# Weighed sums of two steps at every fourth tile, with four buffers of probabilities

## The chip, the cores and the metric

The kernel runs on one core of a Trainium2 chip. The metric is the device time of one execution in microseconds (us). The engines that matter are TensorE (PE, matrix products into the PSUM banks), VectorE (DVE), ScalarE (ACT), GpSimd (POOL) and SyncE (SP, which issues the DMAs). Each runs its own instructions in order and waits on semaphores for the others.

## The reference

The program is a small tower on 16 images: a token embedding, a linear attention, a routed feed-forward net, a softmax attention and, last, a causal attention with experts. The change touches the last stage alone, of which this is the part that costs:

```python
sx = einsum('bsh,ndh->bnsd', x, hl_w) + hl_b          # 16 images, 1024 tokens, 4 heads, 16 features
q = einsum('bnsd,neod->bneso', sx, wq)                # 4 experts for each head
k = einsum('bnsd,nod->bnso', sx, wk)
v = einsum('bnsd,nod->bnso', sx, wv)
scores = einsum('bnesd,bntd->bnest', q, k) * d ** 0.5 + causal
att = softmax(scores, axis=-1)
qkv = einsum('bnest,bntd->bnesd', att, v)
```

Then each token mixes its four experts with a gate, adds a residual, and goes through two layer norms, two small matrices and a gate over the heads. A head of an image has so four causal 1024 x 1024 score matrices, one for each expert, with keys and values in common.

## The kernel before

`causal_heads` handles the 64 heads (16 images x 4) one after the other, each in 24 tiles numbered p = 0 to 23 (the loop of L1752 on TensorE, L1890 on ScalarE, L2088 on VectorE, L2297 on POOL). Two tiles make a step; the first has experts 0 and 1, the second experts 2 and 3. Every engine's program is written out by hand in this order of tiles; no scheduler moves anything.

In each tile TensorE does two score products. The **key product** K(p) (`key_tile`, L1612) makes scores with keys on the partitions and up to 512 queries as columns, for the block of 128 keys that `KEY_STEPS[p // 2]` names, for the head in hand; the row of maxima is already in its operand. ScalarE takes its exponential E(p) (`probabilities`, L1806) into `probs`. The **query product** Q(p) (`query_tile`, L1589) makes scores with queries on the partitions for the head that comes next, and, on the diagonal, adds the causal mask with four short products (L1608). VectorE takes its maxima M(p) (`maximum`, L1924). POOL zeroes what lies above the diagonal of a block in `probs` (`causal`, L2161).

All score products go round a ring of three slots of two PSUM banks: K(p) takes slot 2p mod 3, Q(p) slot 2p + 1 mod 3. So K(p) must wait until M(p-2) has read the slot of Q(p-2) (L1764), and Q(p) until E(p-1) has read that of K(p-1) (L1774).

The **weighed sums** V of a step (`values`, L1623) multiply the step's probabilities of all four experts with the values: four products in four column groups of 32, added up in `ps_o` over the steps of one half of the queries. They come at every even tile, for the step two behind (L1776 to L1784). VectorE takes `ps_o` out (`outputs`, L1949) at tile 10 and at tile 2 of the next head.

At certain tiles, nearly all odd, TensorE has one **small item** more, behind all this (`SLOT_ITEMS`, `EXTRA_ITEMS`): the maxima as rows (m, tiles 1 and 19), the outputs turned into token rows (r, tiles 5 and 17), and by head the products for the next image (x, q, k, s), for v, and for the tail of the image before (fxT, f1, f2, foT, fg). An item writes the bank `ps_m`, which ScalarE or VectorE or both empty at the same tile. Each item waits until the bank's item before is read.

`probs` has three buffers, by step mod 3; ScalarE waits for the sums of the step three behind before it fills one (L1812). SyncE moves the maxima rows into the queries' operand by DMA (`head_maxima`, L1549).

Of the kernel before, what the change touches and what calls it, by code (L numbers as in the profile page):

```python
# [9 lines left out]
F32 = mybir.dt.float32  # L10
F32R = mybir.dt.float32r
# [5 lines left out]
P = 128  # L17
# [1250 lines left out]

KEY_STEPS = [(0, 0), (0, 3), (0, 1), (0, 2), (1, 0), (1, 7), (1, 1), (1, 6), (1, 2), (1, 5), (1, 3), (1, 4)]
QUERY_STEPS = [(3, 0), (0, 0), (7, 0), (1, 0), (4, 0), (2, 0), (5, 0), (4, 1), (6, 0), (5, 1), (7, 1), (6, 1)]  # L1270
# [5 lines left out]
NTILE = 2 * NSTEP  # L1276
assert len(QUERY_STEPS) == NSTEP and NTILE % 3 == 0 and NSTEP % 3 == 0

# [142 lines left out]
def causal_heads(st, ln, xn2, wx, wm, wb, v_bias, no_feature, masks, resid, out):  # L1421
# [8 lines left out]
    sees = st.sb("sees", [64, S], BF16)  # L1430
    m_rows = st.sb("m_rows", [NE, 2, 512], F32R)
    live = [st.sb(f"live{n}", [P, S], BF16) for n in range(NH)]
# [3 lines left out]
    ident_r = st.sb("ident_r", [P, P], F32R)  # L1436
    probs = st.sb("probs", [P, 3, NE, 512])
    oT = st.sb("oT", [P, 2, 512])
# [9 lines left out]
    t_half = st.sb("t_half", [P, NT * NH])  # L1448
    t_c = st.sb("t_c", [P, NT, D])
    t_sq = st.sb("t_sq", [P, NT, D])  # L1450
    fx = st.sb("fx", [P, NT, D])
    y = st.sb("y", [P, NT, D])
    fT = st.sb("fT", [64, S])
    hx = st.sb("hx", [65, S])
# [60 lines left out]
    with nc.Block() as block:  # L1515
        @block.sync
        def _(sp):
# [31 lines left out]
            def head_maxima(g, n, half):  # L1549

                wait(sp, "m_sb", 2 * g + half + 1)
                for j in range(2):
                    sp.dma_start(q_in[n][j][63:128:64, 512 * half:512 * half + 512].bitcast(F32),
                                 m_rows[2 * j:2 * j + 2, half, :].bitcast(F32)).then_inc(s[f"m_in{half}"], 16)

# [32 lines left out]
        def _(pe):  # L1588
# [34 lines left out]
            def values(g, n, step):  # L1623

                c, kb = KEY_STEPS[step]
                q0 = max(512 * c, P * kb)
                w = 512 * (c + 1) - q0
                if step in MASKED:
                    wait(pe, "s2_mask", 2 * len(MASKED) * g + 2 * MASKED.index(step) + 2)
                else:  # L1630
                    wait(pe, "s2_exp", NTILE * g + 2 * step + 2)
                if kb == 0:
                    wait(pe, "o_sb", 2 * g + c)
                for e in range(NE):
                    last = nc.tensor.matmul(ps_o[32 * e:32 * e + 32, q0 - 512 * c:512], v[:, kb, n, :],  # L1635
                                            probs[:, step % 3, e, 0:w], start=kb == 0, stop=step in (3, NSTEP - 1),
                                            tile_position=(0, 32 * e))
                last.then_inc(s["pv_mm"], 1)
# [113 lines left out]
            def body(b, first, last, prev):  # L1752
                for n in range(NH):
# [3 lines left out]
                    for p in range(NTILE):  # L1757
# [12 lines left out]
                        if more:  # L1770
# [4 lines left out]
                            query_tile(g + 1, (n + 1) % NH, p)  # L1775
                        if p % 2 == 0:  # L1776
                            if p >= 4:
                                if n == 0 and p == 4:
                                    wait(pe, "v_sb", 2 * b + 1)
                                if n == 0 and p == 14:  # L1780
                                    wait(pe, "v_sb", 2 * b + 2)
                                values(g, n, p // 2 - 2)
                            elif not (first and n == 0):
                                values(g - 1, (n - 1) % NH, NSTEP + p // 2 - 2)  # L1784
                        if p in items:
# [19 lines left out]
        def _(act):  # L1805
            def probabilities(g, p):  # L1806

                (c, kb), j, step = KEY_STEPS[p // 2], p % 2, p // 2
                w = 512 * (c + 1) - max(512 * c, P * kb)
                wait(act, "s2_mm", NTILE * g + p + 1)  # L1810
                if j == 0:
                    wait(act, "pv_mm", NSTEP * g + step - 2)  # L1812
                nc.scalar.activation(probs[:, step % 3, 2 * j:2 * j + 2, 0:w], ring[(2 * p) % 3][:, :, 0:w], ACT.Exp,  # L1813
                                     scale=float(DH) ** 0.5).then_inc(s["s2_exp"], 1)
# [14 lines left out]
            def maxima(g, half):  # L1829

                wait(act, "m_mm", 2 * g + half + 1)
                nc.scalar.copy(m_rows[:, half, :], ps_m[0:NE, :]).then_inc(s["m_sb"], 1)

# [84 lines left out]
        def _(dve):  # L1918
# [169 lines left out]
            def body(b, first, last):  # L2088
                for n in range(NH):
# [4 lines left out]
                    for p in range(NTILE):  # L2094
# [17 lines left out]
                        if n == 0 and not last:  # L2112
                            if p == 2:
                                ln.center(dve, b + 1, 0, ln.out, b=b + 1)
                            elif p == 8:
                                ln.variance(dve, b + 1, 0)
# [38 lines left out]
        def _(pool):  # L2155
# [5 lines left out]
            def causal(g, p):  # L2161

                step, j = p // 2, p % 2
                wait(pool, "s2_exp", NTILE * g + p + 1)
                block = probs[:, step % 3, 2 * j:2 * j + 2, 0:P]
                nc.gpsimd.affine_select(block, block, pattern=[[0, 2], [1, P]], base=0, channel_multiplier=-1,  # L2166
                                        compare_op=ALU.is_ge, fill=zero).then_inc(s["s2_mask"], 1)
# [308 lines left out]
```

## Time and profile before

| | before |
|---|---|
| runs, us | 3732.18, 3730.62, 3721.57; median 3730.62 |
| profiled execution, us | 3731.08 (span 3729.4) |
| TensorE busy | 3287.7 us, 88% of the span |
| VectorE busy | 2554.8 us, 69% |
| ScalarE busy | 1956.2 us, 52% |
| GpSimd busy | 1285.7 us, 34% |
| the weighed sums, L1635 | 6144 products, 668.1 us |
| the maxima, L1929 | 1536 instructions, 1448.9 us |
| the exponentials, L1813 | 1536 instructions, 1226.1 us |

The busy times are over the whole program; the stage of the change is the last and longest. The ends of matrix products are modelled and products overlap, so TensorE's busy share says less than the starts of its instructions do. An idle time ahead of an instruction, with the engine that ended it, stands in the trace's rows in square brackets.

### The profile page before, as it was taken

What the parts mean: (1) busy time and instruction counts of PE and PEld (TensorE: products, weight loads), DVE (VectorE), ACT (ScalarE), POOL (GpSimd) and SP (SyncE); (2) the same over time, 40 slices, a digit from 0 to 9 for tenths busy, and PEclk for the clock granted to TensorE, in tenths of its full rate; (3) what the DMA queues carried; (4) which work ended last, traced back from release to release, by engine and by line L of the source; (5) the groups of instructions that cost most, each with busy time, mean ns of one, the idle gap of its engine ahead of it and who ended that gap; (6) DMA issues with size and microseconds to landing.
All of it is one profiled execution on the core that took longest, in us unless ns stands there. A gap on an engine that the chain in (4) does not pass through costs nothing.

```text
span 3729.4 us, 64498 instructions
## 1 busy us (share of the span) xinstructions
PE 3287.7 (88%) x25344; PEld 1753.5 (47%) x25344; DVE 2554.8 (69%) x3984; ACT 1956.2 (52%) x2806; POOL 1285.7 (34%) x1928
## 2 busy tenths in 40 slices
PE   8967698887999948999999999999999999999994
PEld 5357544443555434444444444444444444444442
DVE  0155455555666457888788788888888888888881
ACT  0033245553444415666666566666666666666662
POOL 0022211111111122354454444445445445445445
PEclk9955599998999958999999999999999999999996
DMA  6400000000000011222221222212212222122110
GB/s 246 161 1 1 0 1 1 1 1 1 1 1 1 1 37 35 39 44 43 37 44 36 43 38 39 47 35 42 41 36 47 37 40 47 33 44 47 32 31 6
DMA packets 64280, 131.88 MB, mean 35 GB/s; under 512 B 38233, under 2 KB 38361, under 8 KB 61913
## 3 DMA queue, kind: packets, MB, share of 16 engines
q1 hardware_dynamic: 63979, 127.76, 15.8%
q8 instruction: 202, 3.31, 0.4%
q14 instruction: 99, 0.81, 0.1%
HBM read 38.51 MB, written 4.19 MB: 11 GB/s over the span
## 4 chain that ended last, share of the span: by engine, by line
PE 39%; DVE 12%; ACT 7%; issue 4%; POOL 1%; SPq 0%; DMA 0%; POOLq 0%; DVEq 0%
PE exp_ps_o L1635 12%; PE exp_ring L1619 9%; DVE exp_neg_max L1929 7%; PE exp_ring L1596 7%; ACT exp_probs L1813 5%; PE exp_ps_m L1666 3%; PE exp_ring L1608 2%; PE exp_ps_m L1650 1%; PE exp_ps_m L1722 1%; PE exp_ps_m L1688 1%; DVE exp_oT L1954 1%; PE exp_ps_m L1683 1%; ACT exp_fT L1848 1%; PE exp_ps_m L1698 1%; PE exp_ps_m L1658 1%
## 5 line engine op out<-in xcount | busy, mean ns | idle before, releaser
L1929 DVE TENSOR_REDUCE exp_neg_max<-exp_ring 128x2 f32<-128x1024 f32 (+3 forms) x1536 | 1448.9, 953 | 301.7 <-PE exp_ring L1608 194.6
L1813 ACT ACTIVATE exp_probs<-exp_ring 128x1024 f32<-128x1024 f32 (+3 forms) x1536 | 1226.1, 809 | 666.1 <-PE exp_ring L1619 657.7
L2166 POOL TENSOR_SCALAR_AFFINE_SELECT exp_probs<-exp_probs 128x256 f32<-128x256 f32 x1024 | 417.7, 409 | 1221.3 <-ACT exp_probs L1813 1216.3
L1619 PE MATMUL exp_ring<-exp_q,exp_k 64*128 64x512 f32 (+3 forms) x3072 | 718.5, 445 | 50.1 <-DVE exp_neg_max L1929 43.1
L1596 PE MATMUL exp_ring<-exp_k,exp_q 63*128 63x512 f32 (+3 forms) x3072 | 606.2, 380 | 99.0 <-ACT exp_probs L1813 73.9
L1635 PE MATMUL exp_ps_o<-exp_probs,exp_v 128*32 128x512 f32 (+3 forms) x6144 | 668.1, 507 | 3.7 <-POOL exp_probs L2166 3.0
L1619 PEld LDWEIGHTS exp_ring<-exp_q,exp_k 64*128 64x128 f32 x3072 | 306.5, 185 | 638.9 <-DVE exp_neg_max L1929 310.1
L1596 PEld LDWEIGHTS exp_ring<-exp_k,exp_q 63*128 63x128 f32 x3072 | 307.7, 190 | 201.8 <-ACT exp_probs L1813 126.8
L1608 PE MATMUL exp_ring<-exp_masks 64*128 64x128 bf16 x4096 | 309.3, 224 | 0.0
L1168 DVE TENSOR_REDUCE att_neg_max<-att_ps_s 128x1 f32<-128x1024 f32 x128 | 156.4, 1225 | 113.6 <-PE att_ps_s L1016 113.6
L1132 ACT ACTIVATE att_probs<-att_ps_s 128x1024 f32<-128x1024 f32 x128 | 131.1, 1024 | 183.7 <-PE att_ps_s L1016 183.7
L2209 POOL TENSOR_TENSOR exp_t_stat<-exp_t_stat,exp_t_half 128x8 f32<-128x8 f32 x128 | 209.3, 1641 | 2.0 <-DVE exp_t_stat L2028 2.0
L1635 PEld LDWEIGHTS exp_ps_o<-exp_probs,exp_v 128*32 128x32 f32 x6144 | 122.3, 108 | 139.7 <-issue 66.1
L1608 PEld LDWEIGHTS exp_ring<-exp_masks 64*128 64x128 bf16 x4096 | 126.7, 97 | 97.2 <-issue 55.6
L1666 PEld LDWEIGHTS exp_ps_m<-f,exp_oT 128*128 128x128 f32 x1024 | 125.8, 193 | 46.2 <-issue 46.2
L1666 PE MATMUL exp_ps_m<-f,exp_oT 128*128 128x84 f32 x1024 | 145.4, 285 | 0.9 <-DVE exp_oT L1954 0.9
L1044 PE MATMUL att_ps_o<-att_probs,att_xn 128*64 128x512 f32 x512 | 137.9, 617 | 0.1
L328 POOL TENSOR_TENSOR moe_stat<-moe_stat,neg_half 128x8 f32<-128x8 f32 x16 | 26.2, 1638 | 319.2 <-DVE moe_stat L321 319.2
L905 DVE TENSOR_TENSOR moe_h2g<-moe_h,moe_ps_b 128x512 f32<-128x512 f32 x96 | 66.0, 688 | 96.6 <-PE moe_ps_b L698 85.6
L280 DVE COPY h<-tok_ps_h 128x512 f32<-128x512 f32 x16 | 11.1, 692 | 165.4 <-PE tok_ps_h L246 165.4
L233 PE MATMUL tok_ps_e<-tok_x,tok_wt 128*64 128x512 f32 x512 | 114.3, 602 | 0.7 <-ACT tok_wt L264 0.7
L1954 DVE TENSOR_TENSOR exp_oT<-exp_ps_o,exp_live 128x512 f32<-128x512 f32 x128 | 87.8, 686 | 32.0 <-PE exp_ps_o L1635 32.0
(299 smaller groups left out, 4548.8 us busy)
## 6 DMA issues: line engine op xcount, KB each, us to landing
tok_x<-x SPq DMA_DIRECT2D x16, 2176.0 KB, 8.7
exp_q<-exp_q_hi SPq DMA_DIRECT2D x512, 64.0 KB, 2.3
exp_k<-exp_k_hi SPq DMA_DIRECT2D x128, 128.0 KB, 2.4
exp_q<-exp_q_lo SPq DMA_DIRECT2D x256, 64.0 KB, 2.3
exp_k<-exp_k_lo SPq DMA_DIRECT2D x128, 64.0 KB, 2.4
exp_live<-exp_sees SPq DMA_DIRECT2D x256, 32.0 KB, 2.0
exp_q<-exp_m_rows SPq DMA_DIRECT2D x256, 4.0 KB
out<-exp_o SPq DMA_DIRECT2D x16, 256.0 KB, 2.7
```

Source lines behind the costliest of these rows:

```text
L1044: last = nc.tensor.matmul(ps_o[D * k:D * k + D, cols], xn2[q % V4][:, t, 0, :], probs[:, t % 4, cols], start=j == 0, stop=j == PAIRS - 1, ...
L1132: nc.scalar.activation(probs[:, t % 4, :], ps_s[:, 1, :], ACT.Exp).then_inc(s2_exp.sem, 1)
L1168: nc.vector.tensor_reduce(neg_max[:, t:t + 1], ps_s[:, slot, :], axis=AX_X, op=ALU.max, negate=True).then_inc(s1_max.sem, 1)
L1596: last = nc.tensor.matmul(slot[:, e, 0:w], q_in[n][j][64 * e:64 * e + 63, P * qb:P * qb + P], k_in[n][64 * e:64 * e + 63, 512 * c:512 * c ...
L1608: last = nc.tensor.matmul(slot[:, e, cols], masks[rows, 0, part, :], masks[rows, 1, part, :], start=False, stop=part == 1)
L1619: last = nc.tensor.matmul(slot[:, e, 0:w], k_in[n][64 * e:64 * e + 64, P * kb:P * kb + P], q_in[n][j][64 * e:64 * e + 64, q0:q0 + w], star ...
L1635: last = nc.tensor.matmul(ps_o[32 * e:32 * e + 32, q0 - 512 * c:512], v[:, kb, n, :], probs[:, step % 3, e, 0:w], start=kb == 0, stop=step ...
L1666: last = nc.tensor.matmul(ps_m[:, 84 * t:84 * t + 84], oT[:, c, P * t:P * t + P], tw.fw("gate", lo=84 * n, n=84), start=True, stop=True)
L1813: nc.scalar.activation(probs[:, step % 3, 2 * j:2 * j + 2, 0:w], ring[(2 * p) % 3][:, :, 0:w], ACT.Exp, scale=float(DH) ** 0.5).then_inc(s ...
L1929: nc.vector.tensor_reduce(neg_max[:, c, 2 * j:2 * j + 2, qb], ring[(2 * p + 1) % 3][:, :, 0:w], axis=AX_X, op=ALU.max, negate=True).then_i ...
L2166: nc.gpsimd.affine_select(block, block, pattern=[[0, 2], [1, P]], base=0, channel_multiplier=-1, compare_op=ALU.is_ge, fill=zero).then_inc ...
L2209: nc.gpsimd.tensor_tensor(t_stat[:, 1, 2, cols], t_stat[:, 1, 1, cols], t_half[:, cols], ALU.pow).then_inc(s["n_root"], 1)
```

## The change

- The weighed sums of two steps stand together, at tiles 2, 6, 10, 14, 18 and 22, in place of one step at every even tile. At tile p = 6 and later they are of the steps p/2 - 3 and p/2 - 2, at tile 2 of the last two steps of the head before.
- `probs` has four buffers, by step mod 4, and ScalarE waits for the sums of the step four behind.
- Steps 9 and 10 of `KEY_STEPS` change places, (1, 3) before (1, 5), so that the two last steps read only the upper half of the values (the new assertion), the lower half being overwritten from tile 0 of the next image on.
- Memory is freed for the fourth buffer: `t_c` and `t_sq` of the tail's norms become the tiles that the layer norm of the next image uses (with one new wait on VectorE, at tile 2 of an image's first head), and `m_rows` becomes rows 64 to 67 of a tile whose rows 0 to 63 are `fT`.

```diff
-KEY_STEPS = [(0, 0), (0, 3), (0, 1), (0, 2), (1, 0), (1, 7), (1, 1), (1, 6), (1, 2), (1, 5), (1, 3), (1, 4)]
+KEY_STEPS = [(0, 0), (0, 3), (0, 1), (0, 2), (1, 0), (1, 7), (1, 1), (1, 6), (1, 2), (1, 3), (1, 5), (1, 4)]
...
-    probs = st.sb("probs", [P, 3, NE, 512])
+    probs = st.sb("probs", [P, 4, NE, 512])
...
-    t_c = st.sb("t_c", [P, NT, D])
-    t_sq = st.sb("t_sq", [P, NT, D])
+    t_c, t_sq = ln.xc[0], ln.sq[0]
...
-    fT = st.sb("fT", [64, S])
+    f_m = st.sb("f_m", [64 + NE, S])
+    fT, m_rows = f_m[0:64, :], f_m[64:64 + NE, :].rearrange("p (a f) -> p a f", f=512)
...
-                                            probs[:, step % 3, e, 0:w], start=kb == 0, stop=step in (3, NSTEP - 1),
+                                            probs[:, step % 4, e, 0:w], start=kb == 0, stop=step in (3, NSTEP - 1),
...
-                        if p % 2 == 0:
-                            if p >= 4:
-                                if n == 0 and p == 4:
+                        if p % 4 == 2:
+                            if p >= 6:
+                                if n == 0 and p == 6:
                                     wait(pe, "v_sb", 2 * b + 1)
                                 if n == 0 and p == 14:
                                     wait(pe, "v_sb", 2 * b + 2)
+                                values(g, n, p // 2 - 3)
                                 values(g, n, p // 2 - 2)
                             elif not (first and n == 0):
-                                values(g - 1, (n - 1) % NH, NSTEP + p // 2 - 2)
+                                values(g - 1, (n - 1) % NH, NSTEP - 2)
+                                values(g - 1, (n - 1) % NH, NSTEP - 1)
...
                 if j == 0:
-                    wait(act, "pv_mm", NSTEP * g + step - 2)
+                    wait(act, "pv_mm", NSTEP * g + step - 3)
...
                             if p == 2:
+                                wait(dve, "n_out", 2 * b - 2)
                                 ln.center(dve, b + 1, 0, ln.out, b=b + 1)
```

The order on TensorE in a second head, from the weighed sums of tile 14 to the r item of tile 17, before. L1619 is a key product, L1596 a query product, L1608 its causal products, L1635 weighed sums, L1650 the projection of the item k at tile 15, L1666 the item r.

```order
L1635 MATMUL exp_ps_o<-exp_probs,exp_v 32x128 x4
L1619 MATMUL exp_ring<-exp_q,exp_k 128x256 x2
L1596 MATMUL exp_ring<-exp_k,exp_q 128x128 x2
L1608 MATMUL exp_ring<-exp_masks 128x128 x4
L1650 MATMUL exp_ps_m<-exp_xs,exp_wx 128x512 x2
L1619 MATMUL exp_ring<-exp_q,exp_k 128x512 x2
L1596 MATMUL exp_ring<-exp_k,exp_q 128x512 x2
L1635 MATMUL exp_ps_o<-exp_probs,exp_v 32x512 x4
L1619 MATMUL exp_ring<-exp_q,exp_k 128x512 x2
L1596 MATMUL exp_ring<-exp_k,exp_q 128x512 x2
L1666 MATMUL exp_ps_m<-f,exp_oT 128x84 x4
```

The same stretch in the changed kernel, from the second weighed sums back one more:

```order
L1635 MATMUL exp_ps_o<-exp_probs,exp_v 32x512 x4
L1635 MATMUL exp_ps_o<-exp_probs,exp_v 32x128 x4
L1619 MATMUL exp_ring<-exp_q,exp_k 128x256 x2
L1596 MATMUL exp_ring<-exp_k,exp_q 128x128 x2
L1608 MATMUL exp_ring<-exp_masks 128x128 x4
L1650 MATMUL exp_ps_m<-exp_xs,exp_wx 128x512 x2
L1619 MATMUL exp_ring<-exp_q,exp_k 128x512 x2
L1596 MATMUL exp_ring<-exp_k,exp_q 128x512 x2
L1619 MATMUL exp_ring<-exp_q,exp_k 128x512 x2
L1596 MATMUL exp_ring<-exp_k,exp_q 128x512 x2
L1666 MATMUL exp_ps_m<-f,exp_oT 128x84 x4
```

Tile 16 has lost its weighed sums, which come at tile 18; tile 14 has two, step 4 ahead of step 5. Nothing stands any more between the query product of tile 16 and the key product of tile 17.

The start of an image's first head on TensorE, tile 0 to the weighed sums of tile 2, before (L1722 is the item v, L1658 the item m):

```order
L1619 MATMUL exp_ring<-exp_q,exp_k 128x512 x2
L1596 MATMUL exp_ring<-exp_k,exp_q 128x512 x2
L1608 MATMUL exp_ring<-exp_masks 128x128 x4
L1635 MATMUL exp_ps_o<-exp_probs,exp_v 32x512 x4
L1722 MATMUL exp_ps_m<-exp_wx,exp_xs 128x128 x8
L1619 MATMUL exp_ring<-exp_q,exp_k 128x512 x2
L1596 MATMUL exp_ring<-exp_k,exp_q 128x512 x2
L1608 MATMUL exp_ring<-exp_masks 128x128 x4
L1658 MATMUL exp_ps_m<-exp_ident_r,exp_m_cols 4x128 x4
L1619 MATMUL exp_ring<-exp_q,exp_k 128x128 x2
L1596 MATMUL exp_ring<-exp_k,exp_q 128x128 x2
L1608 MATMUL exp_ring<-exp_masks 128x128 x4
```

And in the changed kernel:

```order
L1619 MATMUL exp_ring<-exp_q,exp_k 128x512 x2
L1596 MATMUL exp_ring<-exp_k,exp_q 128x512 x2
L1608 MATMUL exp_ring<-exp_masks 128x128 x4
L1722 MATMUL exp_ps_m<-exp_wx,exp_xs 128x128 x8
L1619 MATMUL exp_ring<-exp_q,exp_k 128x512 x2
L1596 MATMUL exp_ring<-exp_k,exp_q 128x512 x2
L1608 MATMUL exp_ring<-exp_masks 128x128 x4
L1658 MATMUL exp_ps_m<-exp_ident_r,exp_m_cols 4x128 x4
L1619 MATMUL exp_ring<-exp_q,exp_k 128x128 x2
L1596 MATMUL exp_ring<-exp_k,exp_q 128x128 x2
L1608 MATMUL exp_ring<-exp_masks 128x128 x4
L1635 MATMUL exp_ps_o<-exp_probs,exp_v 32x384 x4
```

The item v of tile 0 now follows the query product directly, and the sums of step 10, 384 columns wide by the exchange, wait until tile 2, where those of step 11 follow them.

## Rows read from the trace of the kernel before

**Rows 1.** Page, part 4: shares of the chain that ended last, by line.
```profile
PE exp_ps_o L1635 12%; PE exp_ring L1619 9%; DVE exp_neg_max L1929 7%; PE exp_ring L1596 7%; ACT exp_probs L1813 5%; PE exp_ps_m L1666 3%; PE exp_ring L1608 2%; PE exp_ps_m L1650 1%; PE exp_ps_m L1722 1%; PE exp_ps_m L1688 1%; DVE exp_oT L1954 1%; PE exp_ps_m L1683 1%; ACT exp_fT L1848 1%; PE exp_ps_m L1698 1%; PE exp_ps_m L1658 1%
```
**Rows 2.** Windows: PE, PEld, DVE, ACT, POOL busy us; granted clock; DMA.
```profile
2000.00:2500.00 500.00, 469.00 (x4225) 235.25 (x4221) 416.26 (x613) 322.74 (x466) 229.62 (x379) 0.98 0.22 40
```
**Rows 3.** Line L1813: duration in ns (min/median/max), first and last start.
```profile
L1813 ACT ACTIVATE exp_probs<-exp_ring x1536: 364/912/1043, 1408.3 to 3660.8; 128x1024 f32<-128x1024 f32 x192
```
**Rows 4.** Timeline of TensorE, tiles 20 to 23: start, us, instruction.
```profile
2571.73 0.50 PE L1596 MATMUL exp_ring<-exp_k,exp_q 63*128 63x512 f32 x2
2572.07 0.29 PE L1608 MATMUL exp_ring<-exp_masks 64*128 64x128 bf16 x4
2572.29 1.06 PE L1635 MATMUL exp_ps_o<-exp_probs,exp_v 128*32 128x512 f32 x8
2573.28 0.50 PE L1619 MATMUL exp_ring<-exp_q,exp_k 64*128 64x512 f32 x2
...
2573.86 0.29 PE L1608 MATMUL exp_ring<-exp_masks 64*128 64x128 bf16 x4
2573.96 0.47 PE L1619 MATMUL exp_ring<-exp_q,exp_k 64*128 64x512 f32 x2
2574.91 0.45 PE L1596 MATMUL exp_ring<-exp_k,exp_q 63*128 63x384 f32 x2 [0.47 <-ACT exp_probs L1813]
...
2575.41 0.85 PE L1635 MATMUL exp_ps_o<-exp_probs,exp_v 128*32 128x384 f32 x8
2576.19 0.50 PE L1619 MATMUL exp_ring<-exp_q,exp_k 64*128 64x512 f32 x2
```
**Rows 5.** Timeline of ScalarE and VectorE beside it.
```profile
2573.83 1.94 ACT L1813 ACTIVATE exp_probs<-exp_ring 128x1024 f32<-128x1024 f32 x2 [0.78 <-PE exp_ring L1619]
2576.74 1.02 ACT L1813 ACTIVATE exp_probs<-exp_ring 128x1024 f32<-128x1024 f32 x1 [0.97 <-PE exp_ring L1619]
...
2572.41 1.23 DVE L1929 TENSOR_REDUCE exp_neg_max<-exp_ring 128x2 f32<-128x1024 f32 x1 [0.49 <-PE exp_ring L1608]
```
**Rows 6.** Groups by line and form, 1500 to 3500 us: busy us, mean ns.
```profile
L1813 ACT ACTIVATE exp_probs<-exp_ring 128x1024 f32<-128x1024 f32 x678 | 688.2, 1022 | 312.6 <-PE exp_ring L1619 307.7
L1813 ACT ACTIVATE exp_probs<-exp_ring 128x768 f32<-128x768 f32 x226 | 183.1, 812 | 71.9 <-PE exp_ring L1619 70.0
L1813 ACT ACTIVATE exp_probs<-exp_ring 128x512 f32<-128x512 f32 x225 | 132.9, 598 | 87.0 <-PE exp_ring L1619 87.0
L1722 PE MATMUL exp_ps_m<-exp_wx,exp_xs 128*128 128x128 f32 x224 | 31.0, 281 | 0.0
```
**Rows 7.** Timelines of TensorE, ScalarE, VectorE, second head, tiles 15 to 18.
```profile
2456.68 0.39 PE L1619 MATMUL exp_ring<-exp_q,exp_k 64*128 64x256 f32 x2 [0.47 <-DVE exp_neg_max L1929]
2456.91 0.23 PE L1596 MATMUL exp_ring<-exp_k,exp_q 63*128 63x128 f32 x2
...
2457.34 0.74 PE L1650 MATMUL exp_ps_m<-exp_xs,exp_wx 128*128 128x512 f32 x2
...
2458.34 0.40 PE L1596 MATMUL exp_ring<-exp_k,exp_q 63*128 63x512 f32 x2
2458.67 1.07 PE L1635 MATMUL exp_ps_o<-exp_probs,exp_v 128*32 128x512 f32 x8
...
2460.34 1.12 PE L1666 MATMUL exp_ps_m<-f,exp_oT 128*128 128x84 f32 x8
2461.39 0.44 PE L1619 MATMUL exp_ring<-exp_q,exp_k 64*128 64x384 f32 x2
...
2458.11 0.69 ACT L1822 ACTIVATE exp_k_hi<-exp_ps_m,exp_wb 128x512 fp32r<-128x512 f32 x1 [0.41 <-PE exp_ps_m L1650]
2458.70 1.01 ACT L1813 ACTIVATE exp_probs<-exp_ring 128x1024 f32<-128x1024 f32 x1
...
2455.41 1.22 DVE L1929 TENSOR_REDUCE exp_neg_max<-exp_ring 128x2 f32<-128x1024 f32 x1
...
2459.60 1.22 DVE L1929 TENSOR_REDUCE exp_neg_max<-exp_ring 128x2 f32<-128x1024 f32 x1
```

More of the change, by code:

```diff
@@ L1276 @@
 NTILE = 2 * NSTEP
-assert len(QUERY_STEPS) == NSTEP and NTILE % 3 == 0 and NSTEP % 3 == 0
+assert len(QUERY_STEPS) == NSTEP and NTILE % 3 == 0 and NSTEP % 4 == 0
+assert all(kb >= NT // 2 for c, kb in KEY_STEPS[-2:])
 SLOT_ITEMS = {1: ("m", 1), 5: ("r", 1), 17: ("r", 0), 19: ("m", 0)}
@@ L1430, in causal_heads @@
     sees = st.sb("sees", [64, S], BF16)
-    m_rows = st.sb("m_rows", [NE, 2, 512], F32R)
     live = [st.sb(f"live{n}", [P, S], BF16) for n in range(NH)]
@@ L1553, in head_maxima @@
                     sp.dma_start(q_in[n][j][63:128:64, 512 * half:512 * half + 512].bitcast(F32),
-                                 m_rows[2 * j:2 * j + 2, half, :].bitcast(F32)).then_inc(s[f"m_in{half}"], 16)
+                                 m_rows[2 * j:2 * j + 2, half, :]).then_inc(s[f"m_in{half}"], 16)
             def results(b):
@@ L1811, in probabilities @@
                 if j == 0:
-                    wait(act, "pv_mm", NSTEP * g + step - 2)
-                nc.scalar.activation(probs[:, step % 3, 2 * j:2 * j + 2, 0:w], ring[(2 * p) % 3][:, :, 0:w], ACT.Exp,
+                    wait(act, "pv_mm", NSTEP * g + step - 3)
+                nc.scalar.activation(probs[:, step % 4, 2 * j:2 * j + 2, 0:w], ring[(2 * p) % 3][:, :, 0:w], ACT.Exp,
                                      scale=float(DH) ** 0.5).then_inc(s["s2_exp"], 1)
@@ L1831, in maxima @@
                 wait(act, "m_mm", 2 * g + half + 1)
-                nc.scalar.copy(m_rows[:, half, :], ps_m[0:NE, :]).then_inc(s["m_sb"], 1)
+                nc.scalar.copy(m_rows[:, half, :].bitcast(F32R), ps_m[0:NE, :]).then_inc(s["m_sb"], 1)
             def token_rows(g, n, c):
@@ L2164, in causal @@
                 wait(pool, "s2_exp", NTILE * g + p + 1)
-                block = probs[:, step % 3, 2 * j:2 * j + 2, 0:P]
+                block = probs[:, step % 4, 2 * j:2 * j + 2, 0:P]
                 nc.gpsimd.affine_select(block, block, pattern=[[0, 2], [1, P]], base=0, channel_multiplier=-1,
```

## The prediction

> **What bounds the kernel now.** I read the chain of waits first. Its costliest line is the weighed sums, L1635 with 12%, then the key products, the maxima, the query products and the exponentials [rows 1]: the end is set by a chain that passes from engine to engine. The stage's windows say the same: in 500 us TensorE is busy for 469, VectorE for 416, ScalarE for 323, with a granted clock of 0.98, that is, mostly at 2.4 GHz [rows 2]. The 1536 exponentials start from 1408.3 to 3660.8 us, so a tile takes 2252.5/1535 = 1.467 us, a pair of tiles 2.93 and a head of 24 tiles 35.2 [rows 3]. This stage is 2250 of 3730 us, and the only one the change touches.
>
> Then the timeline, to see which chain it is. I write K, Q, E, M and V for the key product, query product, exponential, maxima and weighed sum of a tile. In rows 4 and 5 the reader is to see one turn: E of tile 21 starts at 2573.83 and runs 1.02 (512 columns of two experts, 128x1024 in the rows), Q of tile 22 starts at 2574.91, 0.06 behind its end; V at 2575.41, 0.50 later; K of tile 23 at 2576.19, 0.78 later; E of tile 23 at 2576.74, 0.55 later. So a pair costs
>
> E + 0.06 + 0.50 + V + 0.55,
>
> here 2.91 with a V of 384 columns and 3.10 with one of 512 (0.99) [rows 4, 5, 6], beside the 2.93 that a pair takes on average. Q stands ahead of V in TensorE's order, and waits for the exponential of the odd tile; V, whose inputs are old, waits behind it. The maxima are not on this turn: the ring gives K(p) the slot of Q(p-2), and M(p-2) is done by then.
>
> **What the change replaces.** V now stands at every fourth tile, two steps long; call that tile B. The turn B+1 to B+4 begins as before: K(B+1), 0.55, E(B+1), 0.06, Q(B+2). From there the old order had 0.50 to V, V, 0.55, E(B+3), 0.06, Q(B+4). The new one has no V there, but TensorE still can't go on: K(B+4) needs the slot of Q(B+2), so it waits for M(B+2). That is 0.68 from Q to M, 1.23 for M (always 512 wide at this tile), 0.05 from M to K (2456.63 to 2456.68), 0.33 to Q(B+4) [rows 4, 5, 7]. The exponentials are the other way round the ring, E(B+2) + E(B+3) + 0.06 = 2.10 against 2.35, so the maxima come last.
>
> - Old piece without V: 0.50 + 0.55 + 1.02 + 0.06 = 2.13. New: 0.68 + 1.23 + 0.05 + 0.33 = 2.29. Without the causal products both lose some 0.17.
> - V itself is moved, not removed. Widths of 512 and 384 take 0.99 and 0.78, so 0.21 for 128 columns and 0.15 that doesn't depend on the width [rows 4]. Joined to another V at most that 0.15 goes, at least nothing; I take 0.10, as the second step's weights must still come in.
> - A turn of four tiles is so 2.29 - 0.10 - 2.13 = 0.06 us longer; where the old E(B+3) was 384 wide (0.81, one turn of six) 0.27. In four turns K(B+4) is only 128 or 256 wide, and Q follows it after 0.23 or less (2456.68 to 2456.91 [rows 7]): 0.10 back each. Per head: 5 x 0.06 + 0.27 - 4 x 0.10 = +0.17.
> - The exchange of steps 9 and 10 puts an E of 512 for one of 384 at tile 19, on the turn: +0.21. Its V and its K move along with it and add up to the same.
>
> A clean head is therefore no shorter: +0.38. **The double sum takes a wait out of two tiles and puts a longer chain, over VectorE, in its place.**
>
> **The small items.** Every image has products for projections, transposes and outputs at odd tiles; the result goes through ps_m to ScalarE and often VectorE. Rows 7 show such an item, k at tile 15 of the second head: K(15) starts at 2456.68, the projection at 2457.34, ScalarE's k_hi at 2458.11, E(16) only at 2458.70, and M(16) at 2459.60, 2.92 after K(15). TensorE doesn't care today: Q(16) goes out at 2458.34 and V(16) runs from 2458.67 for about a us while the other engines do the item. From the parts above Q(16) without an item would start 0.55 + 0.60 + 0.06 = 1.21 after K(15) (E of 256 columns: 0.60 [rows 6]), with it 1.66: today the item costs 0.45. After the change tile 16 is B+2, and M(B+2) is on the turn. Without an item it would start 1.21 + 0.51 = 1.72 after K(15), with it 2.92: 1.20. Net cost 0.7 to 0.75; I take 0.7.
>
> - On third tiles (3, 7, 11, 15, 19, 23) an image has five items that pass over both engines (x twice, q and k in the second head, q in the third): 5 x 0.7 = 3.5. Five more pass over one of the two (v, fxT, f1, the live mask of hx, s); they fit partly beside E and M, and I take 0.2 each: 1.0. Both ends: nothing, if TensorE's new waiting time swallows them; 1.2 each, if today's cost was nothing.
> - The v product at tile 0 takes 31.0 us over 28 = 1.1 [rows 6]. Today it follows V and is on the turn; afterwards tile 0 has no V, and M(0) (0.68 + 1.23) covers it: -1.0 an image.
> - So 3.5 an image, 0.88 a head.
> - The outputs r at tiles 5 and 17 hold TensorE for 1.05 (2460.34 to 2461.39 [rows 7]) between Q(B+3) and K(B+4). At tile 17, counted from the end of E(15): Q(17) at 1.08, r at 1.41, K(18) at 2.46, where the maxima would let it go at 1.85 (Q at 0.06, 0.51 to M, 1.23, 0.05): 0.61. Today K(17) to Q(18) is 1.99 against 1.63 by the exponential: 0.36. At tile 5 (E of 384) 0.40 and 0.57. Together +0.1 to +0.3; I take 0.2.
>
> **At nothing.** ScalarE's wait for a probability buffer now names step s-4, whose V stands at least two tiles ahead, in the block before: nothing queues behind it. VectorE's new wait at tile 2 is for an increment of tile 12 of the head before, 14 tiles or 20 us old; behind it would stand the centring and M(3). The shared tiles keep copy and DMA sizes. POOL's last two masked steps are neighbours now, tiles 20 to 23, and their V stands at tile 2, two tiles after. If one of these covers failed, it would be by some tenths once a head or an image.
>
> **Sum.** 0.38 + 0.88 + 0.2 = 1.46 us a head, x 64 = 93 us. The profiled execution took 3731.1 us (span 3729.4), the median of the runs is 3730.6: **3824 us**, 2.5% slower. With the items at nothing, v still gained: 0.38 + 0.1 - 0.25 = 0.23 a head, 3746. With the five long items at 1.2, the others at 0.7 and no gain from v: 0.38 + 0.3 + 9.5/4 = 3.05 a head, 3926.
>
> **Rivals.**
> 1. *TensorE's own time decides, and changes of form go: faster.* Six changes into V and out of it a head fall away. The price: 0.15 at the join, and at the entry V starts 0.22 after the causal products (2572.07 to 2572.29) where K starts 0.10 after them (2573.86 to 2573.96) [rows 4], so 0.27 a pair, 383 pairs, 103 us: 3628; with half of it, 3680. For it speaks TensorE's 94% in rows 2; against it that busy time is modelled from pipelined products, and that TensorE stood idle for 0.47 ahead of Q(22), for ScalarE [rows 4]. It decides if TensorE doesn't wait at B+3 and B+4. The Trainium skill (TensorEngine Tiling (Array Packing), Key Properties) says that a change of tiling mode drains the array, and this change halves the switches; the 0.15 that is left at no width agrees that a switch costs. The same page of the Trainium skill, section PSUM Bottleneck, speaks the other way: tiling speeds TensorE up but not the engines that empty its banks, and these may then bind. By the first rule the sum would be rival 1, by the second the forecast; the turn in rows 4 and 5 is the second's.
> 2. *No change.* Items hide in TensorE's new waiting time, the join gives all of its 0.15, r stays as covered as today: 0.38 - 0.25 - 0.3 + 0.1 = about 0: 3731.
> 3. *VectorE runs dry.* It is busy for 83% of the stage [rows 2], and more in the second head. A V of 1.9 us instead of 0.99 is longer than the M or two that wait for it; if every block leaves it idle 0.4 us with no slack to catch up, that is 6 x 0.4 = 2.4 a head on top of the sum's clean part (0.38): 2.8, 178 us, 3909.
>
> **How the numbers follow.** Forecast 0.62, its own range 3746 to 3885. Rival 3: 0.10. Rival 2: 0.10. Rival 1, whole or in part: 0.18. The runs differ by 0.3%, about what can be told from no change. Faster 0.18; same 0.09; slower 0.73. The range that leaves two in ten out runs from 3715, into rival 1's small end, to 3900.
>
> **What would show it.** In the profile after: K at tiles 6, 10, 14, 18, 22 and 2 waits for VectorE's maxima (L1929) where today it waits little there; L1929's share of the chain rises and L1635's falls. ScalarE's idle time ahead of E(B+1) grows to some 2 us, three E stand close together. The third heads' and second heads' items at tiles 3, 7, 11 and 15 delay M(B+2); fourth heads, nearly free of them, stay within half a us. The gap between two V of a block would be near 0. I am wrong in the main if K(B+4) doesn't wait for M(B+2), or if M(16) of a second head is late and the next V isn't.

## The result and the profile after

| | before | after |
|---|---|---|
| runs, us | 3721.57 to 3741.12, four runs; median 3731.40 | 3900.58 to 3918.53, four runs; median 3910.11 |
| ratio to before, 95% interval | 1 | 1.0478 [1.0441, 1.0516] |
| profiled execution, us | 3731.08 (span 3729.4) | 3907.20 (span 3905.5) |
| first to last start of the exponentials, us | 2252.5 | 2433.1 |

The changed kernel is 4.8% slower; 3824 had been forecast, 3900 was the upper end. The exponentials say where: from the first to the last they take 180.6 us more, the whole execution 176.1. I call this length the stage below. It is the fairest measure between runs, as the earlier stages, which no kernel here touches, end at times that differ by some 30 us.

The page of the kernel after: busy time of each engine, the granted clock in 40 slices, and the chain by lines (before: [rows 1]).

```profile
PE 3324.9 (85%) x25344; PEld 1830.3 (47%) x25344; DVE 2556.1 (65%) x3984; ACT 1974.1 (51%) x2806; POOL 1279.5 (33%) x1928
PEclk9955699989999679999999998999999999999996
PE exp_ps_o L1635 15%; ACT exp_probs L1815 8%; PE exp_ring L1619 7%; DVE exp_neg_max L1931 6%; PE exp_ring L1596 6%; PE exp_ps_m L1666 4%; PE exp_ring L1608 3%; PE exp_ps_m L1650 2%; PE exp_ps_m L1688 1%; DVE exp_oT L1956 1%; ACT exp_f_m L1834 1%; PE exp_ps_m L1698 1%; PE exp_ps_m L1683 1%; ACT exp_f_m L1850 1%; PE exp_ps_m L1707 1%
```

The exponentials of the kernel after by their line, with the first and the last start (before: [rows 3]):

```profile
L1815 ACT ACTIVATE exp_probs<-exp_ring x1536: 363/916/1057, 1403.8 to 3836.9; 128x1024 f32<-128x1024 f32 x192
```

No engine does more work: the exponentials and maxima are as many and as long, yet TensorE's busy time is 37 us above before, with two fewer changes of form in every four tiles. In the chain the weighed sums rose from 12% to 15% and the exponentials from 5% to 8%; the maxima fell from 7% to 6%. The prediction had asked for the opposite.

The clock's tenths in the page are too coarse for what matters: a row of nines. A window over the stage has it in hundredths. Columns: PE, PEld, DVE, ACT, POOL busy us (instructions), granted clock, DMA. First the kernel before, then the kernel after.

```profile
1500.00:3600.00 2100.00, 1965.94 (x17834) 986.93 (x17826) 1747.03 (x2582) 1353.86 (x1949) 969.12 (x1606) 0.98 0.22 40
```

```profile
1500.00:3600.00 2100.00, 1853.85 (x16441) 981.29 (x16442) 1617.29 (x2386) 1266.18 (x1801) 888.14 (x1483) 0.94 0.20 37
```

The clock has two levels, 1.2 and 2.4 GHz. A mean of 0.94 is 12% of the time at the lower one, 252 of these 2100 us; 0.98 is 84. The clock's records, unrounded, have 242 us after and 65 before, and over the whole stage 285 and 80. If TensorE sets the pace there, 205 us more at half speed lose 102 us, over half of the 181. This is an estimate; the experiments test it.

The waits of the score products in the same window: engine, tile and line, whom it waits for, us in total, times, longest us. Kernel before:

```profile
PEld exp_ring L1619 <- DVE exp_neg_max L1929: 292.7, 455, 1.7
PEld exp_ring L1596 <- ACT exp_probs L1813: 118.3, 290, 1.1
PE exp_ring L1596 <- ACT exp_probs L1813: 68.8, 158, 0.8
PE exp_ring L1619 <- DVE exp_neg_max L1929: 41.3, 160, 0.8
```

Kernel after:

```profile
PEld exp_ring L1596 <- ACT exp_probs L1815: 261.8, 432, 1.7
PEld exp_ring L1619 <- DVE exp_neg_max L1931: 247.6, 433, 1.2
PE exp_ring L1596 <- ACT exp_probs L1815: 153.3, 317, 1.3
PE exp_ring L1619 <- DVE exp_neg_max L1931: 70.4, 192, 0.7
```

PEld is the loading of weights, which overlaps the products; so its waits aren't all lost time, and the two queues' waits aren't to be added up. In the products (PE), Q's waits for E rose from 68.8 to 153.3 us, and K's waits for M, which the prediction made the new bound, from 41.3 to 70.4. In the loads, Q's waits more than doubled and K's fell. VectorE has more idle time, not less: it is busy for 1617 of 2100 us where it was for 1747.

One turn of a third head, tiles 19 to 22, at full clock shows why. TensorE of the kernel after (start, us, instruction; in brackets the idle time before it):

```profile
2583.59 1.50 PE L1635 MATMUL exp_ps_o<-exp_probs,exp_v 128*32 128x512 f32 x16
2585.01 0.50 PE L1619 MATMUL exp_ring<-exp_q,exp_k 64*128 64x512 f32 x2
...
2586.63 0.51 PE L1596 MATMUL exp_ring<-exp_k,exp_q 63*128 63x512 f32 x2 [0.17 <-ACT exp_probs L1815]
...
2588.07 0.50 PE L1596 MATMUL exp_ring<-exp_k,exp_q 63*128 63x512 f32 x2 [0.57 <-ACT exp_probs L1815]
2588.62 0.74 PE L1650 MATMUL exp_ps_m<-exp_xs,exp_wx 128*128 128x512 f32 x2
2589.29 0.50 PE L1619 MATMUL exp_ring<-exp_q,exp_k 64*128 64x512 f32 x2
2589.63 0.35 PE L1596 MATMUL exp_ring<-exp_k,exp_q 63*128 63x384 f32 x2
2590.03 1.92 PE L1635 MATMUL exp_ps_o<-exp_probs,exp_v 128*32 128x512 f32 x16
2591.89 0.49 PE L1619 MATMUL exp_ring<-exp_q,exp_k 64*128 64x512 f32 x2
```

ScalarE and VectorE beside it:

```profile
2585.55 1.02 ACT L1815 ACTIVATE exp_probs<-exp_ring 128x1024 f32<-128x1024 f32 x1 [1.08 <-PE exp_ring L1619]
2586.60 0.57 ACT L1834 CAST exp_f_m<-exp_ps_m 4x512 fp32r<-4x512 f32 x1
2587.20 1.51 ACT L1815 ACTIVATE exp_probs<-exp_ring 128x768 f32<-128x768 f32 x2
2587.31 1.23 DVE L1931 TENSOR_REDUCE exp_neg_max<-exp_ring 128x2 f32<-128x1024 f32 x1 [0.70 <-PE exp_ring L1608]
```

B is tile 18 here. E(19) ends at 2586.57. The m item of tile 19 then holds ScalarE for 0.57, so E(20) only starts at 2587.20. Q(21) starts behind it at 2588.07, the q item of tile 21 at 2588.62, and K(22) behind both at 2589.29. M(20) was done at 2588.54, 0.75 before K(22). This turn runs over both exponentials and over what TensorE has queued behind Q(21), not over the maxima.

Where no item stands behind Q(B+3), it is otherwise. Tiles 13 and 14 of the fourth head after this one:

```profile
2609.49 0.50 PE L1596 MATMUL exp_ring<-exp_k,exp_q 63*128 63x512 f32 x2
2610.28 0.38 PE L1619 MATMUL exp_ring<-exp_q,exp_k 64*128 64x256 f32 x2 [0.29 <-DVE exp_neg_max L1931]
```

Here K(B+4) waits for M(B+2), as forecast. An image has 24 such turns. In most images K(B+4) starts within 0.1 us of the end of M(B+2) at 9 of the 24 (7 at the same tiles before), among them all five without an item behind Q(B+3). Q(B+3) starts within 0.1 us of the end of E(B+2) at 21 of the 24 (2 before).

The two sums of a block do stand without a gap. With 512 columns each they take 1.86 (2590.03 to 2591.89), against 2 x 0.99 apart [rows 4]; with 512 and 256 they take 1.42, against 0.99 + 0.57 (0.99 less twice 0.21 for 128 columns). The join saves 0.12 to 0.14.

### The profile page after: what moved, and what is told of

Read it like the earlier page. It is cut to its first block, busy times and chain, and to the rows that moved or that the text cites. A ratio compares the mean times of both kernels' runs of the same rounds, so it can differ in the third digit from the quotient of the medians.

```text
span 3905.5 us, 64494 instructions
## 1 busy us (share of the span) xinstructions
PE 3324.9 (85%) x25344; PEld 1830.3 (47%) x25344; DVE 2556.1 (65%) x3984; ACT 1974.1 (51%) x2806; POOL 1279.5 (33%) x1928
## 4 chain that ended last, share of the span: by engine, by line
PE 41%; DVE 10%; ACT 9%; issue 4%; POOL 1%; SPq 0%; DMA 0%; POOLq 0%; DVEq 0%
PE exp_ps_o L1635 15%; ACT exp_probs L1815 8%; PE exp_ring L1619 7%; DVE exp_neg_max L1931 6%; PE exp_ring L1596 6%; PE exp_ps_m L1666 4%; PE exp_ring L1608 3%; PE exp_ps_m L1650 2%; PE exp_ps_m L1688 1%; DVE exp_oT L1956 1%; ACT exp_f_m L1834 1%; PE exp_ps_m L1698 1%; PE exp_ps_m L1683 1%; ACT exp_f_m L1850 1%; PE exp_ps_m L1707 1%
## 5 line engine op out<-in xcount | busy, mean ns | idle before, releaser
L1596 PE MATMUL exp_ring<-exp_k,exp_q 63*128 63x512 f32 (+3 forms) x3072 | 643.1, 400 | 201.6 <-ACT exp_probs L1815 175.0
L1619 PE MATMUL exp_ring<-exp_q,exp_k 64*128 64x512 f32 (+3 forms) x3072 | 719.2, 442 | 83.0 <-DVE exp_neg_max L1931 78.6
L1635 PE MATMUL exp_ps_o<-exp_probs,exp_v 128*32 128x512 f32 (+3 forms) x6144 | 636.8, 536 | 3.0 <-POOL exp_probs L2169 3.0
L1619 PEld LDWEIGHTS exp_ring<-exp_q,exp_k 64*128 64x128 f32 x3072 | 318.5, 191 | 425.7 <-DVE exp_neg_max L1931 282.0
L1596 PEld LDWEIGHTS exp_ring<-exp_k,exp_q 63*128 63x128 f32 x3072 | 316.9, 194 | 380.5 <-ACT exp_probs L1815 302.7
L1608 PE MATMUL exp_ring<-exp_masks 64*128 64x128 bf16 x4096 | 324.6, 231 | 0.0
L1635 PEld LDWEIGHTS exp_ps_o<-exp_probs,exp_v 128*32 128x32 f32 x6144 | 169.1, 115 | 288.8 <-issue 221.5
L1608 PEld LDWEIGHTS exp_ring<-exp_masks 64*128 64x128 bf16 x4096 | 131.8, 100 | 108.1 <-issue 75.7
L1666 PE MATMUL exp_ps_m<-f,exp_oT 128*128 128x84 f32 x1024 | 151.8, 294 | 0.9 <-DVE exp_oT L1956 0.9
L1666 PEld LDWEIGHTS exp_ps_m<-f,exp_oT 128*128 128x128 f32 x1024 | 131.3, 201 | 34.4 <-issue 30.4
```

The costliest lines, as they stand in the source:

```text
L1596: last = nc.tensor.matmul(slot[:, e, 0:w], q_in[n][j][64 * e:64 * e + 63, P * qb:P * qb + P], k_in[n][64 * e:64 * e + 63, 512 * c:512 * c ...
L1608: last = nc.tensor.matmul(slot[:, e, cols], masks[rows, 0, part, :], masks[rows, 1, part, :], start=False, stop=part == 1)
L1619: last = nc.tensor.matmul(slot[:, e, 0:w], k_in[n][64 * e:64 * e + 64, P * kb:P * kb + P], q_in[n][j][64 * e:64 * e + 64, q0:q0 + w], star ...
L1666: last = nc.tensor.matmul(ps_m[:, 84 * t:84 * t + 84], oT[:, c, P * t:P * t + P], tw.fw("gate", lo=84 * n, n=84), start=True, stop=True)
```

## The experiments

Three causes are told apart: the chain over the maxima, as predicted; a chain over ScalarE's exponentials and the items; and TensorE's clock. Ratios are to runs of the kernel before on the same chip, with 95% intervals.

### The old place of the sums, all else changed (e1_sides)

```diff
-                        if p % 4 == 2:
+                        if p % 2 == 0:
...
-                                values(g, n, p // 2 - 3)
                                 values(g, n, p // 2 - 2)
...
```

> The changed kernel with the weighed sums back at every even tile, one step each; four buffers, the exchange of steps 9 and 10, the shared tiles and the new wait stay. Theory A (the place of the sums is the cause: a longer turn by the forecast's sum, plus TensorE's clock, which the changed kernel gets at 0.94 of full speed in the stage against 0.98): 3720 to 3760, the exchange costing at most 0.21 x 64 = 13 us. Rival C (the side edits carry the loss): near 3910.

Measured: 1.0061 [1.0029, 1.0093], clock 0.98 in the stage. Four buffers, shared tiles, new waits and the exchange of steps together cost 0.6%; the place of the weighed sums costs the other 4.2 points, and the clock falls to 0.94 with it alone.

### The exchange of steps 9 and 10 alone, in the kernel before (e11_swap)

```diff
-KEY_STEPS = [..., (1, 2), (1, 5), (1, 3), (1, 4)]
+KEY_STEPS = [..., (1, 2), (1, 3), (1, 5), (1, 4)]
```

> The kernel before with steps 9 and 10 of the keys exchanged, nothing else. The kernel with all side edits stood 0.6% above the kernel before; if the exchange carries that (an exponential of 512 in place of 384 columns ahead of tile 20), it shows here: 15 to 25 us more. If the buffers, the shared tiles or the new wait do: within 8 us of the kernel before.

Measured: 1.0054 [1.0032, 1.0076]; the stage is 29.6 us longer, with 124 us of it at 1.2 GHz where the kernel before has 80. That is all of e1_sides' 0.6%. So the buffers, the shared tiles and the waits cost nothing that can be measured, as forecast; the exchange, forecast at 0.21 a head or 13 us, costs 20 to 30, in part by the clock.

### Items one tile later (e3_moved)

```diff
-EXTRA_ITEMS = {(0, 0): ("v", 0), (0, 3): ("v", 1), (1, 3): ("x", 0), (1, 7): ("x", 1), ...
+EXTRA_ITEMS = {(0, 0): ("v", 0), (0, 4): ("v", 1), (1, 4): ("x", 0), (1, 8): ("x", 1), ...
```

The items at tiles 3, 7, 11 and 15 (v, x twice, q, k, fxT, f1 and q) go to 4, 8, 12 and 16.

> The changed kernel with the small items of tiles 3, 7, 11 and 15 (v, x, q, k, fxT, f1) one tile later, behind the query product whose maxima the forecast put on the turn. If items ahead of M(B+2) cost what the forecast took (0.7 and 0.2): 3.5 to 4 us an image less, and with it some of the time at 1.2 GHz: 3800 to 3860. Rival: items cost the same wherever they stand, 3890 to 3930.

Measured: 1.0571 [1.0513, 1.0629], clock 0.94. Nothing is gained, and by the medians nearly a point is lost; the 50 to 110 us less that had been expected didn't come. Standing ahead of M(B+2) is so not what makes the items cost; one tile later they still take time of TensorE and ScalarE in the same turn.

### Half of the maxima at tiles 4m (e4_m_half) and half of the exponentials there (e5_e_half)

Tiles 4m are the tiles B+2. The first kernel takes the maxima there over half of the columns, the second the exponentials; the other half is left out (in the second, `probs` is zeroed once at the start).

```diff
                 wait(dve, "s1_mm", NTILE * g + p + 1)
+                w = w // 2 if p % 4 == 0 else w
                 nc.vector.tensor_reduce(neg_max[:, c, 2 * j:2 * j + 2, qb], ring[(2 * p + 1) % 3][:, :, 0:w],
```

```diff
+                w = w // 2 if p % 4 == 0 else w
                 nc.scalar.activation(probs[:, step % 4, 2 * j:2 * j + 2, 0:w], ring[(2 * p) % 3][:, :, 0:w], ACT.Exp,
```

> The changed kernel, with the maxima of tiles 0 mod 4 taken over half of their columns (work left out). If K(B+4) waits for M(B+2), as the forecast has it, each turn of four tiles gets shorter by 0.25 until the exponentials bind: 6 x 0.25 x 64 = 96 us, 3800 to 3830. Rival: the exponentials and the item between Q(B+3) and K(B+4) bind already: 3870 to 3910.

> The changed kernel with the exponentials of tiles 0 mod 4 taken over half of their columns (work left out). If the turn runs over E(B+1), E(B+2), Q(B+3) and not over M(B+2), as half the maxima gave nothing in heads without long items, half of E(B+2) takes 0.3 to 0.5 off most turns until the maxima bind: 64 x 6 x 0.2 to 0.4 = 75 to 150 us, 3750 to 3830. If the forecast's M(B+2) binds: 3880 to 3910.

Measured: half of M 1.0396 [1.0333, 1.0459], half of E 1.0201 [1.0155, 1.0247]. The same window of the kernel with half of M, then of the one with half of E:

```profile
1500.00:3600.00 2100.00, 1855.74 (x16640) 986.44 (x16642) 1478.19 (x2412) 1273.15 (x1818) 891.53 (x1497) 0.95 0.20 38
```

```profile
1500.00:3600.00 2100.00, 1872.51 (x17068) 997.31 (x17064) 1668.62 (x2478) 1191.36 (x1871) 912.79 (x1532) 0.96 0.21 39
```

VectorE lost 139 us of work in this window and the kernel gained 0.8 of a point, with an interval that still meets that of the kernel after; ScalarE lost 75 us and the kernel gained 2.8 points. So most turns run over E(B+2), and few over M(B+2) alone. With half of M, K's waits for M in the products fell from 70 to 39 us, but Q's for E rose from 153 to 185: the time went to the other path. With half of E, Q's fell to 99, and K's rose to 107: the maxima stand close behind. The clock rose by 0.01 with half of M and by 0.02 with half of E, so neither gain is the chain's alone.

### Key products three times at tiles 4m and 4m+1 (e2_hold)

The product is repeated into the same slot with the same operands, at tiles where TensorE would wait; each repeat writes the same scores again.

```diff
-                for e in range(2):
+                for e in [0, 1] * (3 if p % 4 < 2 else 1):
```

> The changed kernel with each key product of tiles 0 and 1 mod 4 done three times into the same slot, so that TensorE works where it would wait. Theory A: the granted clock of the stage rises from 0.94 towards 0.98 and, of the 277 us that the stage spends at 1.2 GHz, most go at half a microsecond each: 3800 to 3860, although TensorE has 64 x 12 x 0.43 = 330 us more to do. Rival B (the longer turn is all, the clock only a sign of it): 3900 to 3950 even where the clock rises.

Measured: 1.0437 [1.0393, 1.0481], clock 1.00. The clock is held throughout, but twelve fillers a head also delay what stands behind them, and the time is that of the kernel after within the intervals. Theory A's 3800 to 3860 didn't come; 3908 is where rival B had put it. But the run doesn't part the clock's gain from the filler's price, so by itself it decides nothing.

### The same filler at four places where the clock falls (e9_hold_four), and at four others (e10_hold_else)

In the stage of after the clock falls 49 times, 47 of them at four places: tile 14 of the first heads, 5 and 13 or 14 of the third and 20 to 22 of the fourth. In the kernel before it falls 15 times. One fall of after, in the windows of after (same columns):

```profile
2566.00:2573.00 7.00, 6.18 (x53) 3.81 (x53) 6.21 (x9) 4.16 (x6) 0.82 (x2) 0.96 0.32 56
2573.00:2580.00 7.00, 7.00 (x46) 4.33 (x46) 2.93 (x7) 1.43 (x3) 1.23 (x3) 0.55 0.00 0
```

and in the timeline of TensorE: the sums of an earlier block, the waits ahead of the fall, and the sums in it:

```profile
2535.65 1.28 PE L1635 MATMUL exp_ps_o<-exp_probs,exp_v 128*32 128x512 f32 x16
...
2565.92 0.50 PE L1596 MATMUL exp_ring<-exp_k,exp_q 63*128 63x512 f32 x2 [0.99 <-ACT exp_probs L1815]
...
2570.58 0.50 PE L1619 MATMUL exp_ring<-exp_q,exp_k 64*128 64x512 f32 x2 [0.44 <-DVE exp_neg_max L1931]
...
2571.80 1.73 PE L1688 MATMUL exp_ps_m<-f,exp_hx 65*128 65x64 f32 x10 [0.37 <-DVE exp_hx L2035]
...
2575.59 2.36 PE L1635 MATMUL exp_ps_o<-exp_probs,exp_v 128*32 128x512 f32 x16
2577.89 0.58 PE L1619 MATMUL exp_ring<-exp_q,exp_k 64*128 64x256 f32 x2
```

Ahead of the fall TensorE waits three times, for 1.80 us in all. The sums of 512 and 128 columns then take 2.36, which took 1.28 at full clock. The engines behind TensorE are then idle for most of the time: VectorE is busy for 2.93 of 7 us, ScalarE for 1.43.

```diff
-                for e in range(2):
+                for e in [0, 1] * (3 if (n, p) in ((0, 12), (0, 13), (2, 4), (2, 5), (2, 12), (2, 13), (3, 20), (3, 21)) else 1):
```

The control has ((0, 4), (0, 5), (1, 4), (1, 5), (1, 12), (1, 13), (3, 4), (3, 5)) in its place.

> The changed kernel with the key products of only eight tiles of an image done three times: tiles 12, 13 of the first head, 4, 5, 12, 13 of the third and 20, 21 of the fourth, the four places at which the changed kernel's trace shows the clock fall to 1.2 GHz. Theory A (about half of the loss is the clock): the granted clock from 1500 to 3600 us rises from 0.94 to 0.98 or more, and the 252 us at 1.2 GHz in that window go at 0.45 each, less 0.3 to 0.4 a turn for the filler (4 turns x 16 images: 20 to 25 us): 80 to 100 us below the changed kernel, 3800 to 3840. Rival B (the turn is all): no gain, 3900 to 3940.

> The same filler, as much of it, at four other places: tiles 4, 5 of the first, second and fourth heads and 12, 13 of the second, where the clock doesn't fall. Theory A: the clock stays near 0.94 and the time rises by the filler's price alone, 10 to 30 us: 3915 to 3945. Rival (repeated key products help in some other way, for example by keeping the order of waits): a gain like that of the filler at the four places, below 3860.

Measured: at the falls 1.0219 [1.0172, 1.0267], elsewhere 1.0514 [1.0453, 1.0574]. Window and exponentials of the kernel with the filler at the falls:

```profile
1500.00:3600.00 2100.00, 1872.40 (x17588) 1013.05 (x17588) 1681.80 (x2482) 1315.74 (x1877) 914.48 (x1536) 0.99 0.21 39
```

```profile
L1815 ACT ACTIVATE exp_probs<-exp_ring x1536: 362/918/1058, 1437.0 to 3777.4; 128x1024 f32<-128x1024 f32 x192
```

and of the control:

```profile
1500.00:3600.00 2100.00, 1872.35 (x16778) 1008.46 (x16776) 1614.83 (x2374) 1261.76 (x1790) 878.53 (x1471) 0.94 0.20 38
```

```profile
L1815 ACT ACTIVATE exp_probs<-exp_ring x1536: 362/910/1061, 1415.6 to 3866.2; 128x1024 f32<-128x1024 f32 x192
```

As many repeated products, and opposite effects. At the falls the clock goes from 0.94 to 0.99 and the stage from 2433.1 to 2340.4, 92.7 less; elsewhere the clock stays and the stage is 2450.6, 17.5 more. This is the filler's price as far as one trace of each can tell; the intervals of the ratios, 1.0514 and 1.0478, overlap. More work on TensorE, and 2.6 points less time: the clock's cost is shown, at 93 us, or 110 if the filler costs the same in both places. The time at 1.2 GHz went from 285 us to 46, and half of these 239 is 119. The kernel before has time at 1.2 GHz too, so not all of the 93 to 110 is due to the change (e8_before_hold).

### The sums one step at a time at odd tiles (e7_v_odd)

```diff
                         key_tile(g, n, p)
+                        if p % 2 == 1:
+                            ...
+                                values(g, n, p // 2 - 2)
...
```

> The changed kernel's buffers and steps, with one step of weighed sums at every odd tile, ahead of the query product instead of behind it, so that V fills the wait for the exponential before it; outputs one tile later. From the forecast's parts the turn then runs over the maxima: 0.33 + V + 0.51 + M + 0.05 a pair, with mean V 0.78 and mean M 0.95 2.62 against 2.93 before: 3650 to 3760. If the order of Q and V is of no weight: near 3730 to 3770.

Measured: 1.0317 [1.0279, 1.0355], clock 0.98. My expectation missed. At the old clock and one step at a time, the kernel is still 3.2% slower, so the place of V in TensorE's queue has a price of its own. Here V stands between K and Q of the odd tile, so Q(p) waits for V. That this is where the time goes is argued and not shown: no run parts it.

### The filler in the kernel before (e8_before_hold)

```diff
-                for e in range(2):
+                for e in [0, 1] * (3 if (n, p) in ((0, 10), (0, 12), (0, 14), (2, 12), (2, 14), (3, 14), (3, 16)) else 1):
```

> The kernel before, with key products done three times at tiles 10, 12, 14 of the first head, 12, 14 of the third and 14, 16 of the fourth, the tiles around which its own trace shows the clock fall. Theory A: the 84 us or so that its stage spends at 1.2 GHz (0.98 of 2100 us) go, at 0.45 each, less the filler's price: 10 to 30 us below the kernel before, 3700 to 3720. If the filler lies on the turn there: no change or some 10 us more.

Measured: 3709.63 against 3736.37, 0.9921 [0.9898, 0.9944]. Its window and exponentials:

```profile
1500.00:3600.00 2100.00, 1983.46 (x18431) 1016.95 (x18430) 1757.92 (x2602) 1370.62 (x1969) 975.23 (x1618) 1.00 0.22 40
```

```profile
L1813 ACT ACTIVATE exp_probs<-exp_ring x1536: 364/912/1042, 1408.1 to 3638.7; 128x1024 f32<-128x1024 f32 x192
```

The kernel before had 65 us at 1.2 GHz in this window (84 by the rounded clock); they are gone, the stage is 21.9 us shorter, and this version beats both kernels, by 0.8% and some 5%.

Together with e9_hold_four this parts the 181 us. Holding the clock takes 92.7 us off the kernel after and 21.9 off the kernel before, so 71 of the 181 are the clock that the change lost. With the clock held in both, the change still costs 2340.4 less 2230.6, 110 us; if the 34 us that e9_hold_four still spends at 1.2 GHz beyond e8_before_hold cost half of that, 93. Both stages have fillers in them, eight tiles of an image and seven, whose price at these places no run measured.

## Why the prediction was wrong in its number

**The step that failed** is a term that the sum doesn't have: TensorE's clock. The first part reads it as 0.98 [rows 2], and everything after adds durations at 2.4 GHz. The change lowers it to 0.94. That costs 71 us of the 181, or 88 by the lower figure for the rest (e9_hold_four with its control, against e8_before_hold). The forecast of +93 had no place for it, and neither had the range: its upper end was made of dearer items and of rival 3. The rows to ask were there. Before, the clock was already not at 1, so some places fell, and the sum itself put new waiting time on TensorE at B+3 and B+4. What that does to the clock should have been a rival with a price.

**The rest of the sum was nearly right in size, in part by luck.** With the clock held in both kernels the change costs 93 to 110 us; 93 were forecast, of which 13 for the exchange, which took 20 to 30. But the parts don't fit. First to fourth heads are then longer by 1.7, 1.6, 2.7 and 1.1 us; the forecast's terms make -0.2, 3.6, 1.9 and 0.6 (the fillers stand in all but the second). What was too much for the items of second heads made up for what was too little elsewhere.

**And its mechanism holds in the smaller part of the turns.** "K(B+4) waits for M(B+2)" is so at 9 of an image's 24 turns, and with half of M(B+2) gone only 0.8 of a point came back, by intervals that meet. The prediction had both ways round the ring, 2.35 over the maxima and 2.10 over the exponentials, and took the longer one. It left out on the shorter way that Q(B+3) stands ahead of K(B+4) in TensorE's queue, with an item often between them (0.55 and 0.67 in the turn above), and that ScalarE's share of an item delays E(B+2) (0.63). With these the exponentials' way is the longer one in that turn, and K(B+4) starts over 0.1 us after the end of M(B+2) at 15 of the 19 turns with an item. A difference of 0.25 was too little to choose by without adding up what each queue holds.

**The turn that it started from isn't the usual one.** The prediction read one turn of tiles 20 to 23 as the stage's. In the trace before, Q of an even tile starts within 0.1 us of the end of its exponential at 20 of an image's 48 even tiles, and K at tiles 10 and 14 of the first, second and fourth heads already waits for the maxima, where it was said to wait little. The 3.10 for that turn with a V of 512 should be 3.12.

**Point by point.** The figures by head are means over the 14 images between the first and the last, from the start times of the key products.

- Clean turns: right. In the four turns from tile 3 to tile 19 of fourth heads, with hardly an item and no time at 1.2 GHz, the change adds 0.11 us in all (20.74 to 20.85); 4 x 0.06 less a few tenths had been forecast, and "within half a us". But the fifth turn there, tiles 19 to 23, rises from 7.44 to 9.77 with the clock at 1.2 GHz in every image; with the filler it is 7.99. For fourth heads as a whole the step missed.
- Items: the sign right, sizes and places wrong. Second heads, where four of the five long items stand and the clock falls in neither kernel, grew by 1.6, where 3.6 follow from the forecast's terms. Third heads grew by 5.8, mostly at the clock's falls (the turn over tiles 11 to 15 went from 6.03 to 8.39, with the filler 6.63). Moving the items behind B+2 made it no better.
- The join: right, 0.12 to 0.14 saved; 0.10 was taken. The Trainium skill (TensorEngine Tiling (Array Packing), Key Properties) has a change of tiling mode drain the array; one change less and a time shorter by 0.12 at least agree with it. Rival 1 made 103 us of the changes of form and has fallen, since TensorE waits at B+3 and B+4.
- At nothing: right for buffers, shared tiles and the new waits (e1_sides less e11_swap is 0.07 of a point). The exchange costs half as much again as forecast, or more, in part by the clock.
- Rival 2 fell with the result. Rival 3 gave 3909, the measured time to a microsecond, and is wrong all the same: half of M(B+2) gave next to nothing. A number that fits shows no mechanism.
- What would show it: the signs named first missed (the maxima's share of the chain fell; K waits for them at 9 of 24 turns, where it did at 7); the gap between the two sums is near 0, as said. E(B+1) waits 1.08 in the turn above and 1.34 in the mean, where some 2 us had been forecast.

## What to carry to other kernels

Where TensorE waits in turns with other engines, a new order can have two prices, its chain and TensorE's clock; read the granted clock of the stage in hundredths, find where it falls, and put a bound for it into the sum. To test it, repeat a product into the slot that it fills anyway, at the places where the clock falls, and run the same filler elsewhere as a control; if the first alone is faster and its clock rises, the clock was the price, and the filler may stay. Hold the clock in the kernel before too, so that its share isn't charged to the change. And where two paths differ by a few tenths, add to each what stands ahead of the waiting instruction in its engine's queue before choosing one.

## What the runs showed of the hardware that was not expected

- In the fall shown the clock goes to 1.2 GHz though TensorE's records show it busy for 6.18 of the 7 us at whose end it starts, and no single wait of its products ahead of it is over 1 us.
- A fall makes itself felt twice: the weighed sums of 640 columns take 2.36 us instead of 1.28, and in the 7 us behind it VectorE is busy for only 2.93 and ScalarE for 1.43.
- Work that computes nothing new makes a kernel faster: eight repeated tiles of an image's 96 take 2.6 points off the kernel after, seven take 0.8% off the one before. The Trainium skill (TensorE: Matmul & The Clock Gate, What's actually happening) calls the throttled state the default, which activity releases; that the filler helps where the clock falls and not elsewhere agrees. The Trainium skill (Perfetto Trace Analysis, Matmul Optimizations) advises to run products back to back in batches, as power follows use. The change did so with the weighed sums, and the clock fell from 0.98 to 0.94: here the measurement decides. What the new place did to the clock is measured; that it did so by taking products away from the tiles between the batches is argued.
